# A wait of VectorE moved, and the weight casts put behind the last load of x

### What does this kernel compute?

```python
xn = layernorm(x)                        # x: 32 x 2048 x 1024, float32
q, k, v = heads(xn @ Wq + bq), heads(xn @ Wk + bk), heads(xn @ Wv + bv)
qf, kf, vf = rfft(q), rfft(k), rfft(v)   # along the 2048 tokens
idx  = top_k(abs(qf).mean(-1), 64)       # 64 frequencies of each head
attn = softmax((qf.real[idx] * kf.real[idx]).sum(-1) / 8)
out_freq = broadcast(qf.mean(2)); out_freq[idx] = attn * vf.real[idx]
attention = irfft(out_freq) @ Wo + bo
ffn = (silu(xn @ wg.T) * (xn @ wu.T)) @ wd.T    # wg, wu, wd: int32 / 127
return x + attention + ffn
```

### What does the change do?

VectorE no longer waits for the zeroed tiles and the six constants before the first statistics; it does so in the first sequence just ahead of the products with `eones` that fill `w48`. The casts of the attention weights are issued after the GpSimd operations of tiles 12, 13, 14 and 15 (before: 5, 8, 11 and 14). After those of tile 11, GpSimd waits until all 16 tiles of x have landed.

```diff
-CAST_AT = {5: "Wq", 8: "Wk", 11: "Wv", 14: "Wo"}
+CAST_AT = {12: "Wq", 13: "Wk", 14: "Wv", 15: "Wo"}
...
-        v.wait_ge(zeroed, 2)
-        v.wait_ge(const_ld, 16 * 6)
         for b in range(NB):
             if b == 0:
                 for t in range(19):
...
             then(v.tensor_scalar(out=qm[:, 0, :], in0=qm[:, 0, :], scalar1=1.0 / NF, scalar2=None,
                                  op0=ALU.mult))
+            if b == 0:
+                v.wait_ge(zeroed, 2)
+                v.wait_ge(const_ld, 16 * 6)
             v.tensor_mul(w48[:, :, 0:16], eones[:],
...
                 g.tensor_tensor(out=nmr[:, i:i + 1], in0=ve[:, i, 1:2], in1=rstd[:, i:i + 1],
                                 op=ALU.mult).then_inc(rstd_done, 1)
+                if b == 0 and t == 11:
+                    for i in range(8):
+                        g.wait_ge(xs_ld[i], 32)
                 if b == 0 and t in CAST_AT:
                     nm = CAST_AT[t]
                     g.dma_start(out=W_s[nm], in_=W_in[nm]).then_inc(cast[nm], 16)
```

### What did one profiled run look like?

How to read it: one execution, slowest core, us unless ns; L and a number is a source line. 1 busy time by engine, 2 the same in 40 slices (tenths; PEclk the granted TensorE clock), 3 DMA queues, 4 the chain that set the end, 5 groups by cost and what they waited for, 6 DMA issues and landing times.

```text
span 2991.9 us, 35747 instructions; the slowest of 8 cores (2988.5 to 2991.9 us)
## 1 busy us (share of the span) xinstructions
PE 2847.4 (95%) x14288; PEld 1380.3 (46%) x14288; DVE 1038.8 (35%) x1408; ACT 523.5 (17%) x588; POOL 120.8 (4%) x299
## 2 busy tenths in 40 slices
PE   1499999999999999999999999999999999999999
PEld 1255444444456444444445544444445644444444
DVE  4455462211246455211134546321124633112112
ACT  3232230011022232001003223101102221100110
POOL 3100020000000021000000002000000000000000
PEclk9999999999999999999999999999999999999999
DMA  9998866431432274442342245343244213233212
GB/s 179 158 142 124 191 185 191 116 95 57 134 110 85 57 225 147 117 113 75 82 136 87 78 144 191 106 123 96 70 114 130 85 42 126 73 101 106 78 43 102
DMA packets 154866, 345.11 MB, mean 115 GB/s; under 512 B 60432, under 2 KB 60560, under 8 KB 152848
## 3 DMA queue, kind: packets, MB, share of 16 engines
q1 hardware_dynamic: 132512, 261.02, 31.2%
q0 software_dynamic: 1456, 27.27, 7.5%
q10 hardware_dynamic: 20736, 54.54, 4.6%
HBM read 302.95 MB, written 81.79 MB: 129 GB/s over the span
## 4 chain that ended last, share of the span: by engine, by line
PE 93%; DVE 2%; DMA 2%; issue 1%; ACT 1%; another core or an unknown queue 1%; SPq 0%; POOL 0%; DVEq 0%; ACTq 0%; POOLq 0%
PE pw L647 44%; PE pw L662 22%; PE pw L430 7%; PE pw L469 4%; PE pw L530 4%; PE pw L434 4%; DMA rH<-x 1%; PE pw L665 1%; PE pw L619 1%; PE pw L512 1%; PE pw L497 1%; PE pw L445 1%; PE pw L556 0%; PE pw L626 0%
## 5 line engine op out<-in xcount | busy, mean ns | idle before, releaser
L647 PE MATMUL pw<-xnT,rS 128*128 128x512 bf16 x6144 | 1327.4, 379 | 0.0
L647 PEld LDWEIGHTS pw<-xnT,rS 128*128 128x128 bf16 x6144 | 601.2, 98 | 724.9
L662 PE MATMUL pw<-rW,rH 128*128 128x512 bf16 x3072 | 673.5, 379 | 14.0 <-DVE rH L888 14.0
L888 DVE TENSOR_TENSOR rH<-pw,rH 128x1024 bf16<-128x1024 f32 x192 | 235.0, 1224 | 890.8 <-PE pw L647 889.4
L662 PEld LDWEIGHTS pw<-rW,rH 128*128 128x128 bf16 x3072 | 300.0, 98 | 378.3 <-issue 17.7
L1045 ACT ACTIVATE rH<-pw 128x1024 bf16<-128x1024 f32 x192 | 196.6, 1024 | 1326.3 <-PE pw L647 1326.2
L430 PE MATMUL pw<-rH,rW 128*128 128x342 bf16 x1536 | 340.0, 308 | 0.0
L904 DVE SCALAR_TENSOR_TENSOR rN<-pw,rN 128x1024 f32<-128x1024 f32 x64 | 78.4, 1224 | 549.5 <-PE pw L665 549.5
L434 PE MATMUL pw<-rH,rW 128*128 128x341 bf16 x768 | 236.9, 308 | 0.0
L430 PEld LDWEIGHTS pw<-rH,rW 128*128 128x128 bf16 x1536 | 145.5, 98 | 78.9 <-issue 2.3
L469 PE MATMUL pw<-rW,rH 128*128 128x512 bf16 x512 | 115.8, 379 | 1.3 <-DVE rH L827 1.3
(11 more groups left out here) (165 smaller groups left out, 1534.4 us busy)
## 6 DMA issues: line engine op xcount, KB each, us to landing
rS<-gu_s SPq DMA_DIRECT2D x192, 512.0 KB, 4.1
rN<-x SPq DMA_DIRECT2D x112, 512.0 KB, 4.9
out<-rN ACTq DMA_DIRECT2D x64, 512.0 KB, 2.6
rW<-wd_s SPq DMA_DIRECT2D x12, 2048.0 KB, 12.0
gu_s<-gu POOLq DMA_DIRECT2D x24, 512.0 KB, 11.4
xn_s<-rN ACTq DMA_DIRECT2D x48, 256.0 KB, 2.4
rH<-x SPq DMA_DIRECT2D x16, 512.0 KB, 9.6
rW<-Wq_s SPq DMA_DIRECT2D x4, 2048.0 KB, 15.0
```

What stands on the lines that cost most here:

```text
L647: m = t.matmul(pw[u.slot][:, HALF[eta]], gw[buf][:, g, dc, :], xnT[:, dc, at:at + 512], start=(dc == 0), stop=(dc == 7))
L662: t.matmul(pw[u.slot][:, HALF[eta]], hT[:, hc, i * 128:(i + 1) * 128], wd[:, hc, HALF[eta]], start=(hc == 0), stop=False)
L888: v.tensor_mul(hT[:, hc, :], pw[u.slot][:, :], hT[:, hc, :]) \
```

### How long did it take before?

| | before |
|---|---|
| median of 3 runs | 2993.43 us |
| the profiled execution's own time | 2993.48 us |
| its span, slowest core | 2991.9 us |
| spans of the 8 cores | 2988.5 to 2991.9 us |
| PE busy | 2847.4 us (95%) |
| VectorE (DVE) busy | 1038.8 us (35%) |
| ScalarE (ACT) busy | 523.5 us (17%) |
| GpSimd (POOL) busy | 120.8 us (4%) |

### What was expected?

The prediction took TensorE as full except in the first slice, so only the time before the first projection could shrink. Wq's load limited the 48 us earlier spectrum to about 10 us gained: 2983 us, range 2955 to 2995 us.

### What happened to the run time?

The kernel now needs 0.79% more time.

The changed kernel takes 3017.45 us (median of 4 runs, 3013.27 to 3018.97), against 2993.6 us before: the ratio is 1.0079, with a 95% interval of [1.0059, 1.0098]. It is slower by about 24 us, where 2983 us was forecast.

What follows compares the result with a forecast made beforehand.

Steps and rivals of the forecast that it cites:

- the spectrum begin near 73 us and end near 100 us: Before the first projection: folding done near 73 us, spectrum near 100 us, 48 us ahead of before, with x complete by about 45 us.
- the wait would move to the load of Wq: Ahead of the first projection: Wq's cast starts near 53 us and four casts stand back to back until about 134 us.
- the landing of that load, put at 139 us: Wq's load moves some 1.5 MB from 73 to 134 us, lands near 139 us; first projection about 10 us earlier.
- 25 GB/s: Load queue's rate beside a running cast, from one 512 KB tile in the 20.9 us from 78.9 to 99.80 us.
- its likeliest case: The central forecast for the whole kernel: first projection about 10 us earlier, later stages moving with it, 2983 us.
- the way to the slower side: Feed-forward casts hold Wq's load at 25 GB/s as well; it lands near 157 us or later, time about 3003 us.
- The start of the first projection in the kernel before was read as 148.7 us: First projection with Wq begins at 148.71 us, behind a spectrum that begins at 121.37 us and takes 27.3 us.
- TensorE was full everywhere but in the first slice of the page: Whole kernel: TensorE is idle only in the first slice, so the change can act only before the first projection.
- the later stages move with the first projection: Everything after the first projection moves earlier with it, by about 10 us.
- the bound of 48 us for a load with a better share: On the faster side, a better share for the load queue would bring up to 48 us, 2945 us.

### Why was the prediction wrong?

The main cause of the slower time: the change puts the four weight casts back to back, with the feed-forward casts right behind them, and the load of Wq has to run beside them. Beside a cast the load moved one packet for each packet of the cast, and its packets are 2 KB where the cast's are 32 KB: 8 GB/s. On the slowest core it took 88.7 us and landed at 167.6 us, and the first projection began 23 us later than before (16 to 23 us over the cores), although the spectrum was ready 46 us earlier. With the rows of that one load made 16 KB long, and nothing else altered, it took 44.3 us and the kernel 2993.5 us in place of 3017.45 us: the loss was gone.

- That x would land early and the spectrum begin near 73 us and end near 100 us was right: it began at 75.2 us, and the wait for Wq began at 99.5 us.
- That the wait would move to the load of Wq, and that the casts would run back to back to about 134 us, was right in kind; they ended at 140 us, and TensorE waited 68.7 us.
- The step that failed is the landing of that load, put at 139 us: 1.5 MB of it were to be moved beside the casts, at 25 GB/s, and the last 0.6 MB behind them with nothing in the way. Both terms were wrong. Beside the casts it got 0.13 to 0.16 MB in 20 us, 6.5 to 8 GB/s, and 0.45 MB in the 60 us to 139 us.
- The 25 GB/s came from a tile of x (512 KB) that landed 20.9 us behind the one ahead. But the cast beside it did not run through all of that time. The queues of the kernel before, 79 to 95 us and 95 to 99 us (packets, MB, share of 16 engines; q0 carries the cast, q1 the loads):

```profile
q0 software_dynamic: 48, 1.57, 87.1%
q1 hardware_dynamic: 48, 0.20, 6.6%
```

```profile
q1 hardware_dynamic: 130, 0.47, 46.4%
q0 software_dynamic: 16, 0.00, 0.2%
```

- While the cast moved bytes, the loads got 0.20 MB in 16 us, 13 GB/s; then 0.47 MB in 4 us. And a tile of x is read in rows of 4 KB, Wq in rows of 2 KB: at one packet in turn that halves the 13 GB/s, which is about what Wq got.
- So when the attention casts ended, not 0.6 MB but 1.6 MB of the load were left, and then the casts of the feed-forward weights, which the forecast counted at nothing in its likeliest case, ran beside it. On the slowest core 0.87 MB were moved from 140 to 145 us, before the next of them moved any bytes: 0.6 MB would have fitted in there by that number (an estimate), 1.6 MB did not. With the feed-forward casts held back until Wq had landed, the projection began at 141 to 144 us, in place of 160 to 168 us, though the rate beside the attention casts was as low (0.13 MB in 20 us). So the low rate by itself cost 2 to 5 us against the 139 us, and the rest came when the load met the feed-forward casts. The prediction had named them as the way to the slower side (a landing at 157 us or later, 3003 us); it was their weight in the likeliest case that was wrong.
- The start of the first projection in the kernel before was read as 148.7 us from the chain of waits, which shows only the longest pieces; on the timeline it is 145.9 us on the same core, 142.5 to 145.9 us over all cores. The comparison was about 3 us too kind. And that TensorE was full everywhere but in the first slice of the page was misread: the second was not full either. Nothing in the sum hangs on that.
- The clock was left out of the sum. It fell to 0.50 while TensorE stood still, and the first 25 matmuls took 5.6 us in place of 3.6 us: 2 us.
- That the later stages move with the first projection, and the bound of 48 us for a load with a better share, were wrong too. With the rows of 16 KB the projection began some 20 us ahead of the kernel before (119 to 124 us), and the time was the same as before. With each cast held until the load ahead of it had landed, the first projection followed the spectrum with no wait, near 99 us; but the kernel took 3005.2 us. The casts now ended so late that TensorE lost 50.5 us between 300 and 380 us at the head of the feed-forward part. In the kernel before the last cast, issued at 312.8 us, takes 18.6 us and lands just as that part begins (331.3 us), so a later end of the casts, or an earlier start of that part, is paid there.

VectorE's move by itself was no part of the loss worth naming: alone it took 2997.6 us, ratio 1.0014 [1.0003, 1.0025], and the casts' part alone gave 1.0075 [1.0053, 1.0097] against 1.0079 for both. What stays open is how much the earlier spectrum could be worth if the casts got out of the way of every load. The nearest trial held each attention cast until the load ahead of it had landed and spaced out the last three feed-forward casts; over all cores the time did not move (ratio 0.9995 [0.9952, 1.0037]), and the slowest of the four cores that could be compared took 2984 us, against 2991 us for the kernel before on the same chip.

### What carries over to other kernels?

Before a transfer is moved out of the way of one load, look for the next load that will run beside it, and follow the whole row of transfers to its end: here the wait went from x to Wq, and with that mended from Wq to the feed-forward weights. The gap between two bulk transfers may be what lets a load through, so a tidy back-to-back order can be worse than a paced one. Beside the casts the load's rate followed from the packet sizes of the two. So take such a rate from the packets and bytes of its queue in a stretch in which the other runs throughout, not from the time between two landings, and give loads that must run there long contiguous rows.

### What did the runs show of the hardware?

- A load in 2 KB rows beside a cast from DRAM to DRAM got 0.13 to 0.16 MB in 20 us, one packet for each packet of the cast (77 for 78); loads of x in 4 KB rows got 0.20 MB in 16 us (48 for 48); with 16 KB rows 0.92 MB in 20 us, again one for one (56 for 57). With no cast beside them, loads mostly in 2 KB rows reached 206 and 260 GB/s.
- A cast of one 1024 x 1024 weight took about 20 us, alone (18.4 and 19.9 us from issue to landing, with each held until the load ahead of it had landed) or in a row of four (landings some 20 us apart). The profile counts its bytes in packets of 32 KB (48 for 1.57 MB), longer than the rows that the loads are read in, and besides them some under 512 B.
- In a wait of TensorE of 68.7 us the granted clock stood at 0.50 for most of the time (means of 0.55 and 0.50 over its two parts), and the cost behind it was 2 us: small beside the wait.
